# Raw scores in the dispatch rows, the normalisation at the reload, GpSimd adding the bias, and matmuls on constants ahead of the router

### What is the reference?

```python
def _L0_ffn_ref(hidden_states, router_weight, e_score_correction_bias, gate_up_proj, down_proj, shared_gate, shared_up, shared_down):
    E, K, H, I, SI = (32, 8, 128, 64, 256)
    CAP, LIMIT, SCALE = 256, 7.0, 2.5
    x = hidden_states.reshape(T, H)
    scores = jax.nn.sigmoid(x @ router_weight.T)
    _, idx = jax.lax.top_k(scores + e_score_correction_bias, K)
    w = jnp.take_along_axis(scores, idx, axis=1)
    w = w / (w.sum(-1, keepdims=True) + 1e-20) * SCALE
    # pos: how many earlier tokens chose the same expert; keep = pos < CAP
    # xe: the kept tokens of each expert, (E, CAP, H)
    gu = jnp.einsum('ech,eoh->eco', xe, gate_up_proj)
    h = silu(min(g, LIMIT)) * clip(u, -LIMIT, LIMIT)      # g, u: halves of gu
    ye = jnp.einsum('eci,ehi->ech', h, down_proj)
    # each token: the sum of its kept experts' rows of ye, each times its w
    shared = silu(hidden_states @ shared_gate.T) * (hidden_states @ shared_up.T) @ shared_down.T
    return routed + shared

x = x + 0.5 * _L0_ffn_ref(_layernorm(x), ...)       # stage 1
x = x + _L0_attn_ref(_layernorm(x), ...)            # stage 2, gated attention
x = x + 0.5 * _L0_ffn_ref(_layernorm(x), ...)       # stage 3
x = x + 0.5 * _L1_ffn_ref(_layernorm(x), ...)       # stages 4 to 6: top-1 experts,
x = x + _L1_attn_ref(_layernorm(x), ...)            # retention, top-1 experts
x = x + 0.5 * _L1_ffn_ref(_layernorm(x), ...)
```

### What was edited?

The table's rows now carry the raw scores instead of the normalised weights, stored once the sigmoids of a piece are done. The sum of a token's chosen scores is computed beside steps 4 to 7 of the expert loop, its reciprocal (times 1.25) beside step 8, and this factor multiplies the sums at the reload: VectorE does it within the addition for the even table, tile by tile, and ScalarE scales the odd table, tile by tile, ahead of VectorE's addition. GpSimd adds the bias in the front. TensorE runs matmuls of a constant with 512 columns: 8 ahead of its first wait, 2 after the transposes of each group, and 16 after the last router matmuls; their bank is read by nothing.

```diff
             self.sbuf(f"{n}_bf", [P, P], BF16) for n in ("upper", "later", "before"))
         self.earlier_bf, self.same_chunk_bf, self.next_expert_bf, self.next_set_bf = (
             self.sbuf(f"{n}_bf", [P, P], BF16) for n in ("earlier", "same_chunk", "next_expert", "next_set"))
+
+        self.filler_bf = self.sbuf("filler_bf", [P, BANK], BF16)
         self.tile_weight_bf = self.sbuf("tile_weight_bf", [P, SETS1], BF16)
         self.slot_number_bf = self.sbuf("slot_number_bf", [P, CAP], BF16)
         self.own_tile_size_bf = self.sbuf("own_tile_size_bf", [P, SET], BF16)
...
             nc.vector.memset(m.zeros[:], 0.0).then_inc(derived, 1)
             nc.vector.memset(m.ones_bf[:], 1.0).then_inc(derived, 1)
             nc.vector.memset(m.ones_row8[:], 1.0).then_inc(derived, 1)
+            nc.vector.memset(m.filler_bf[:], 1.0).then_inc(derived, 1)
             dve.wait_ge(const_loaded, 16)
             nc.vector.tensor_copy(m.identity_bf[:], m.c("identity")).then_inc(derived, 1)
             nc.vector.tensor_copy(m.upper_bf[:], m.c("upper")).then_inc(derived, 1)
...
 
         xn = s.sbuf("xn", [P, TILES, H])
         xn_t = s.sbuf("xn_t", [P, TOKENS])
-        scores, weights = (s.sbuf(n, [P, TILES, E0]) for n in ("scores", "weights"))
-        biased, rest = (s.sbuf(n, [P, PIECE, E0]) for n in ("biased", "rest"))
+        scores = s.sbuf("scores", [P, TILES, E0])
+        biased, rest = s.sbuf("biased", [P, 2, PIECE, E0]), s.sbuf("rest", [P, PIECE, E0])
         top = s.sbuf("top", [P, PIECE, TOPK])
-        total, inverse = (s.sbuf(n, [P, PIECE]) for n in ("total", "inverse"))
+
+        total, factor = (s.sbuf(n, [P, TILES]) for n in ("total", "factor"))
         picked = s.sbuf("picked", [P, TILES, E0], BF16)
 
         chosen, chosen_before = (s.sbuf(n, [P, E0, TILES], BF16) for n in ("chosen", "chosen_before"))
...
         gate_bank, up_bank = (m.banks[:, n, :].rearrange("p (c i) -> p c i", c=SI // P) for n in (5, 6))
         shared_bank = m.banks[:, 7, 0:UNIT * H]
 
+        filler_bank = m.banks[:, 4, :]
         dispatch = dram["dispatch0"]
         rows_dram = dispatch[0:TOKENS, :].rearrange("(n p) c -> p n c", p=P)
...
                 for half in range(HALVES):
                     sp.dma_start(down[I0 * half:I0 * half + I0, :, :], dram["L0_ffn_down"]).then_inc(expert_loaded, 16)
                 for n in range(PIECES):
-                    sp.wait_ge(weights_ready, ONE + n + 1)
-                    sp.dma_start(rows_dram[:, piece(n), H:ROW], weights[:, piece(n), :]).then_inc(rows_stored, 16)
+                    sp.wait_ge(scores_ready, ONE + PIECE // GROUP * (n + 1))
+                    sp.dma_start(rows_dram[:, piece(n), H:ROW], scores[:, piece(n), :]).then_inc(rows_stored, 16)
                 for table in sums_dram:
                     sp.dma_start(table, m.zeros[:, 0:H].unsqueeze(1).broadcast_to([P, TILES, H])).then_inc(sum_cleared, 16)
...
                     nc.vector.tensor_scalar(reached[:, g % 2, :], m.slot_number_bf[:], before[:, g:g + 1], None,
                                             ALU.is_gt).then_inc(reached_ready, 1)
 
-                wide = [P, PIECE, E0]
                 for n in range(PIECES):
-                    at = piece(n)
-                    dve.wait_ge(scores_ready, ONE + PIECE // GROUP * (n + 1))
-                    chained(nc.vector.tensor_tensor(biased[:], scores[:, at, :], bias[:].unsqueeze(1).broadcast_to(wide),
-                                                    ALU.add))
+                    dve.wait_ge(biased_ready, ONE + n + 1)
                     for t in range(PIECE):
-                        last = nc.vector.max(top[:, t, :], biased[:, t, :])
+                        last = nc.vector.max(top[:, t, :], biased[:, n % 2, t, :])
                     chained(last)
                     for t in range(PIECE):
-                        last = nc.vector.match_replace(rest[:, t, :], top[:, t, :], biased[:, t, :], -1e30)
+                        last = nc.vector.match_replace(rest[:, t, :], top[:, t, :], biased[:, n % 2, t, :], -1e30)
                     chained(last)
-                    nc.vector.tensor_tensor(picked[:, at, :], rest[:], biased[:], ALU.is_lt).then_inc(picked_ready, 1)
-                    dve.wait_ge(picked_ready, ONE + n + 1)
-
-                    chained(nc.vector.tensor_tensor(rest[:], picked[:, at, :], scores[:, at, :], ALU.mult))
-                    chained(nc.vector.tensor_reduce(total[:], rest[:], AX, ALU.add))
-                    if n == PIECES - 1:
-                        dve.wait_ge(counts_summed, ONE + 1)
-                        nc.vector.tensor_scalar(tile_count[:], count_bank, 1.0, None, ALU.mult).then_inc(count_ready, 1)
+                    nc.vector.tensor_tensor(picked[:, piece(n), :], rest[:], biased[:, n % 2], ALU.is_lt).then_inc(picked_ready, 1)
+                dve.wait_ge(counts_summed, ONE + 1)
+                nc.vector.tensor_scalar(tile_count[:], count_bank, 1.0, None, ALU.mult).then_inc(count_ready, 1)
+                dve.wait_ge(before_summed, ONE + 1)
+                nc.vector.tensor_scalar(before[:], before_bank, 1.0, None, ALU.mult).then_inc(before_ready, 1)
+                dve.wait_ge(before_ready, ONE + 1)
+                reach(0)
+
+                def add_scores(n):
+
+                    chained(nc.vector.tensor_tensor(rest[:], picked[:, piece(n), :], scores[:, piece(n), :], ALU.mult))
+                    chained(nc.vector.tensor_reduce(total[:, piece(n)], rest[:], AX, ALU.add))
+
+                def invert():
+
                     chained(nc.vector.tensor_scalar(total[:], total[:], 1e-20, None, ALU.add))
-                    chained(nc.vector.reciprocal(inverse[:], total[:]))
-                    if n == PIECES - 1:
-                        dve.wait_ge(before_summed, ONE + 1)
-                        nc.vector.tensor_scalar(before[:], before_bank, 1.0, None, ALU.mult).then_inc(before_ready, 1)
-                        dve.wait_ge(before_ready, ONE + 1)
-                        reach(0)
-                    nc.vector.scalar_tensor_tensor(weights[:, at, :], rest[:], 0.5 * ROUTED_SCALE,
-                                                   inverse[:].unsqueeze(2).broadcast_to(wide),
-                                                   ALU.mult, ALU.mult).then_inc(weights_ready, 1)
+                    chained(nc.vector.reciprocal(factor[:], total[:]))
+                    nc.vector.tensor_scalar(factor[:], factor[:], 0.5 * ROUTED_SCALE, None, ALU.mult).then_inc(factors_ready, 1)
 
                 def look_up(q):
...
                         activated(n + 1)
                     for q in PAIRS_BESIDE.get(n, ()):
                         look_up(q)
+                    if 4 <= n < 4 + PIECES:
+                        add_scores(n - 4)
+                    if n == 4 + PIECES:
+                        invert()
                     for k in UNITS_BESIDE.get(n, ()):
                         if k:
                             add_shared(k - 1)
...
                     step(n)
                 add_shared(UNITS - 1)
                 dve.wait_ge(x_updated, ONE + UNITS)
+                dve.wait_ge(factors_ready, ONE + 1)
                 for n in range(PIECES):
                     dve.wait_ge(reloaded[n], ONE + 16)
-                    nc.vector.tensor_tensor(m.x[:, piece(n), :], xn[:, piece(n), :], m.x[:, piece(n), :],
-                                            ALU.add).then_inc(x_updated, 1)
+                    for t in range(PIECE * n, PIECE * n + PIECE):
+                        last = nc.vector.scalar_tensor_tensor(m.x[:, t, :], xn[:, t, :], factor[:, t:t + 1], m.x[:, t, :],
+                                                              ALU.mult, ALU.add)
+                    last.then_inc(x_updated, 1)
                 dve.wait_ge(x_updated, ONE + UNITS + PIECES)
                 for n in range(PIECES):
-                    dve.wait_ge(reloaded_odd[n], ONE + 16)
+                    dve.wait_ge(odd_scaled, ONE + n + 1)
                     nc.vector.tensor_tensor(m.x[:, piece(n), :], odd_sums[:, piece(n), :], m.x[:, piece(n), :],
                                             ALU.add).then_inc(x_updated, 1)
                     dve.wait_ge(x_updated, ONE + UNITS + PIECES + n + 1)
...
                 gated(0)
                 for n in range(STEPS0):
                     step(n)
+                act.wait_ge(factors_ready, ONE + 1)
+                for n in range(PIECES):
+                    act.wait_ge(reloaded_odd[n], ONE + 16)
+                    for t in range(PIECE * n, PIECE * n + PIECE):
+                        last = nc.scalar.activation(odd_sums[:, t, :], odd_sums[:, t, :], ACT.Copy, scale=factor[:, t:t + 1])
+                    last.then_inc(odd_scaled, 1)
 
             @block.tensor
             def _(pe):
+
+                def fill(count):
+
+                    for _ in range(count):
```

(23 more changed lines are left out.)

### What does the profiler show before the change?

How to read it: one execution, slowest core, us unless ns; L and a number is a source line. 1 busy time by engine, 2 the same in 40 slices (tenths; PEclk the granted TensorE clock), 3 DMA queues, 4 the chain that set the end, 5 groups by cost and what they waited for, 6 DMA issues and landing times. The chain is left out here.

```text
span 1173.4 us, 24381 instructions
## 1 busy us (share of the span) xinstructions
PE 794.3 (68%) x8708; PEld 636.3 (54%) x8708; DVE 569.5 (49%) x1809; ACT 350.6 (30%) x891; POOL 598.1 (51%) x586
## 2 busy tenths in 40 slices
PE   2556766724969999847366766606788729779982
PEld 2544655622536666637245655506688618758872
DVE  7734422127646666579444312245544256645532
ACT  2311221103943343233111211102355414225551
POOL 0378888860036666400578888830477600027771
PEclk9999997665979999876557976755799959759997
DMA  7953333362000000008833333376111130241125
GB/s 232 230 123 46 46 49 45 44 111 73 1 1 2 0 0 0 2 1 224 221 47 44 48 46 46 41 159 221 44 53 53 43 80 1 76 173 48 53 50 158
DMA packets 115842, 86.01 MB, mean 73 GB/s; under 512 B 17778, under 2 KB 106100, under 8 KB 115124
## 3 DMA queue, kind: packets, MB, share of 16 engines
q1 hardware_dynamic: 86196, 55.89, 17.2%
q0 software_dynamic: 29568, 29.12, 14.5%
HBM read 50.70 MB, written 34.28 MB: 72 GB/s over the span
## 5 line engine op out<-in xcount | busy, mean ns | idle before, releaser
L841 POOL DMA_INDIRECT sum<-s_y,s_index x128 | 205.0, 1602 | 39.0 <-issue 35.7
L1473 POOL DMA_INDIRECT s_xs<-normed,s_source x78 | 77.7, 996 | 186.8 <-DVE s_target L1561 163.7
L820 POOL DMA_INDIRECT s_got<-dispatch,s_index x128 | 127.3, 995 | 49.1 <-issue 35.7
L1487 POOL DMA_INDIRECT token_out<-s_y,s_target x78 | 77.6, 995 | 38.5 <-DVE s_y L1582 19.6
L572 DVE TENSOR_TENSOR s_y<-banks,s_weight 128x512 f32<-128x512 f32 x32 | 22.1, 691 | 153.1 <-POOLq L838 132.3
L1636 ACT ACTIVATE s_h_t<-banks,s_current 128x128 f32<-128x128 f32 x312 | 88.7, 374 | 4.6 <-PE banks L1734 4.0
L1748 PE MATMUL banks<-s_experts,s_h_t 128*128 x624 | 84.4, 278 | 2.7 <-DVE s_y L1582 2.7
L1734 PE MATMUL banks<-s_xs_t,s_current 128*128 128x128 f32 x624 | 84.3, 279 | 0.0
L1734 PEld LDWEIGHTS banks<-s_xs_t,s_current 128*128 128x128 f32 x624 | 80.9, 201 | 0.4
L1748 PEld LDWEIGHTS banks<-s_experts,s_h_t 128*128 128x128 f32 x624 | 75.8, 191 | 3.9 <-issue 3.4
L743 PE MATMUL banks<-s_gate_up,s_got_t 128*128 128x128 f32 x256 | 57.2, 393 | 22.0 <-ACT s_got_t L638 22.0
(11 more groups left out here) (276 smaller groups left out, 1821.9 us busy)
## 6 DMA issues: line engine op xcount, KB each, us to landing
sum<-zeros SPq DMA_DIRECT2D x4, 2048.0 KB, 13.1
s_experts<-in_L_ffn_in SPq DMA_DIRECT2D x2, 2068.0 KB, 9.7
s_gate_up<-in_L_ffn_gate_up SPq DMA_DIRECT2D x2, 2048.0 KB, 9.3
dispatch<-s_xn SPq DMA_DIRECT2D x8, 512.0 KB, 9.0
s_down<-in_L_ffn_down SPq DMA_DIRECT2D x4, 1024.0 KB, 11.2
s_xn<-sum SPq DMA_DIRECT2D x8, 512.0 KB, 6.2
s_xn_t<-sum SPq DMA_DIRECT2D x8, 512.0 KB, 6.9
normed<-s_xn SPq DMA_DIRECT2D x8, 512.0 KB, 3.8
```

What stands on the lines that cost most here:

```text
L820: pool.indirect_dma_start(got[:, step % RING, n % GROUP, :], None, dispatch, bass.IndirectOffsetOnAxis(ap=index[:, n:n + 1], axis=0)).then ...
L841: pool.indirect_dma_start(sums[expert % 2], bass.IndirectOffsetOnAxis(ap=index[:, c:c + 1], axis=0), y[:, step % 2, c % GROUP, :], None, c ...
L1473: pool.indirect_dma_start(xs[:, n % XRING, :], None, normed, bass.IndirectOffsetOnAxis(ap=source[:, n:n + 1], axis=0)).then_inc(gathered[n ...
L1487: pool.indirect_dma_start(dram["token_out"], bass.IndirectOffsetOnAxis(ap=target[:, n:n + 1], axis=0), y[:, n % RING, :], None).then_inc(r ...
```

### How long did it take before?

| | |
|---|---|
| runs | 1178.17 us median, 1174.6 to 1179.72 |
| profiled execution | 1175.21 us, its span 1173.4 us |
| busy, share of the span | PE 68%, PEld 54%, DVE 49%, ACT 30%, POOL 51% |
| stage 1, routed | 16.2 to 277.2 us; first gather 50.90, last scatter 254.64, last statistics end 277.2 |
| stage 3, routed | 533.2 to 794.6 us; first gather 567.92, last scatter 772.06 |
| L841 POOL scatter into the sums | x128, 205.0 us busy, 1602 ns each |
| L820 POOL gather | x128, 127.3 us busy, 995 ns each |
| L940 POOL tensor_tensor, 128x512 f32 | x32, 1049 ns each |
| L716 PE, bf16, 256 columns | 390 ns each |
| ACT L1138, 128x128 f32, one | 0.28 us |
| granted clock | 285 to 289 us: 0.50; 289 to 292 us: 0.97; 550 to 600 us: 0.50; 20 to 40 us: 1.00 |

### Did it help?

The kernel needs nearly the same time, 0.19% more.

Over 20 runs each the changed kernel takes 1177.46 us (median) and the kernel before 1176.61 us; the ratio is 1.0019, with a 95% interval of 1.0010 to 1.0028. By that ratio the change made the kernel 0.2% slower, some 2 us, where 6.6 us less were forecast; the two medians differ by only 0.85 us. The changed kernel's times fall into two groups, 14 from 1175.6 to 1178.9 us with a mean of 1177.2 and six from 1180.3 to 1183.0, and no execution of the second group was profiled. The profiled execution of the changed kernel has a span of 1174.4 us, against 1173.4.

The account below looks back on a forecast made before the run. VectorE (4.90 us a piece) and TensorE (about 4.9 us) were taken to share the front's bound. First gather 5.3 us earlier, reload plus 2.0 us: net 3.3 us a stage, 6.6 in two, giving 1171.5 us, range 1163 to 1184.

Parts of the forecast that it names:

- The clock would rise and hold: Routed front, TensorE: eight matmuls at the start raise the clock; a group takes about 1.85 us instead of 2.45.
- a clock that stays low: Routed front, TensorE: if the clock does not rise, constant matmuls of about 0.42 us lengthen each group by 0.85 us.
- VectorE would be rid of 2.1 us a piece: Routed front: VectorE loses bias, product, reduction, reciprocal and weights, about 2.1 us of 4.90 a piece; 2.8 us stay.
- GpSimd's addition of the bias: Routed front, last piece: GpSimd's addition takes 0.6 us in place of 0.42.
- The raw scores would be stored long before the index: End of the front: raw scores are stored long before, so the first gather no longer waits and starts 5.3 us earlier.
- the wait for the weights: First gather: it waited for the weights, about 0.9 us behind the index; this wait would go.
- The loop would move as a block with its first gather: Expert loop: it is GpSimd's, indirect DMAs 0.3 us apart, so it moves as a block with its first gather.
- The reload would cost 2.0 us a stage: Reload at stage end: ScalarE's eight scalings, about 2 us, precede VectorE's first odd addition, adding 2.0 us.
- The forecast's slower end: Whole kernel: if the clock stays low, each stage loses about 9 us, 1196 us; chance 0.19 slower by over 0.5%.

### Why was the prediction wrong?

The forecast was 1171.5 us, faster by 6.6 us, and the kernel became slower: the ratio of 20 runs each is 1.0019 (1.0010 to 1.0028). The main cause is that the front's gain was held up in the stores of the scores, which the DMA queue issued late behind other loads while the DMA engines were full (a busy share of 0.95 to 1.20 from 28 to 48 us), and that the scaling at the reload, which has nothing to hide behind, was paid in full. In the traces the first index comes 6.1 us earlier in each routed stage, the last scatter only 1.3 and 1.9 us earlier, and the reload takes 2.9 and 2.8 us longer. With the old reload put back into the changed kernel, the routed sums left unnormalised, that stretch is as short as before again to 0.4 us; the ratio to the kernel before was 1.0013 (0.9989 to 1.0036) in one series and 0.9972 (0.9954 to 0.9991) in a second, together some 3.7 us less than with the change (an estimate). With the 2 MB load of `gate_up` issued behind the stores of the scores it is 0.9954 (0.9931 to 0.9977), 7.6 us less.

**The clock would rise and hold, a group taking 1.85 us instead of 2.45.** Right. The groups are 1.71 us apart, and eight router matmuls take 0.97 us where they took 1.75. In stage 3 the granted clock of the front rose from 0.53 to 0.87. In the kernel before, TensorE was busy through nearly the whole front (19.21 us of the 20 from 20 to 40 us) and its router matmuls still took 1.75 us for eight. What the forecast took for fillers under a clock that stays low, 0.85 us for two, is what the first two pairs of stage 1 took in the kernel before with the fillers alone (21.48 to 22.33 and 23.19 to 24.04 us).

**VectorE would be rid of 2.1 us a piece, and both cuts were needed.** Right. The bias, product, reduction, reciprocal and weights are gone from the front, and 2.7 to 2.9 us of VectorE's work stay for each piece, where 2.8 was forecast. The matmuls on constants alone in the kernel before gave a ratio of 1.0003 (0.9985 to 1.0020), with VectorE's pieces still 4.90 us apart. With the matmuls on constants taken out of the changed kernel, the kernel took about 2.2 us more (ratio 1.0038, 1.0021 to 1.0054), with the marks of the last piece 5.3 us later and the first gather 1.4 us later. GpSimd's addition of the bias took 0.73 us where 0.6 was forecast, and did not matter.

**The raw scores would be stored long before the index, so that the first gather starts 5.3 us earlier.** This step failed first. The gather started 2.0 and 2.7 us earlier, although the index came 6.1 us earlier and not 4.5. One term of the 5.3 us was never there: some 0.9 us for the wait for the weights, read from a first gather that starts 0.9 us behind the end of the index. With `gate_up` moved behind the stores the index alone releases the first gather of stage 1, and it still starts 0.9 us behind it (46.23 us against 45.32). In the kernel before, the weights had landed 0.5 us ahead of the gather; in the changed kernel the gather follows the landing of the last store by 0.3 us. So the weights did not hold it, though the profile names them. The last scores were ready at 36.0 us, the fourth store of them was issued by 46.3 us, and the gather started at 49.2 us, 4.9 us behind the end of the index, 4.0 us more than the hand-over takes. With the matmuls on constants taken out the last scores were ready 5.6 us later in the stage, and the last store of them was issued 30.1 us after its start instead of 29.8: what held the last store was the queue, not the scores. The page before already showed a DMA share of nine tenths in the slice from 29 to 59 us, and its trace has the queue at work on the stores and loads of this front from 21.1 to 48.6 us, with 11.6 us of that waiting for weights; the scores do away with this waiting, not with the rest. How long one issue takes is not fixed. The detail by line, duration of one issue minimum, median and maximum in ns, first for the stores of the scores in the changed kernel, then for a store of four times the bytes in stages 4 and 6 of the kernel before, where nothing is issued beside it from 800 to 806 us (share of the DMA engines 0.69 from 800 to 804 us, 198 GB/s):

```profile
L465 SPq DMA_DIRECT2D dispatch<-s_scores x8: 582/1458/9123, 33.6 to 560.8; - x8
```

```profile
L1445 SPq DMA_DIRECT2D normed<-s_xn x8: 359/363/402, 800.1 to 1022.9; - x8
```

An issue that takes 0.36 us there took up to 9.1 us here. Windows of stage 1 in the changed kernel, whose last two columns are the busy share of the DMA engines and GB/s:

```profile
28.00:36.00 8.00, 1.00 1.20 324
36.00:40.00 4.00, 1.00 0.98 209
40.00:44.00 4.00, 1.00 0.95 196
44.00:48.00 4.00, 0.50 1.01 154
```

The engines are full throughout, with a share of 0.95 to 1.20. From 28 to 36 us they move 4203 packets, 78 of them under 512 bytes, at 324 GB/s; from 44 to 48 us 4222 packets, 4061 of them under 512 bytes (a row of scores has 128), at 154 GB/s. From 36 to 44 us it is 202 GB/s with 217 packets, 119 of them under 512 bytes, so the size of the packets is not shown to be all of it. In the kernel before they had slack in 44 to 48 us, a share of 0.65, while the queue waited for weights:

```profile
44.00:48.00 4.00, 1.00 0.65 87
```

That the load ahead was the cause is shown by moving `gate_up` behind the stores: the last store was then issued 3.6 and 2.8 us earlier in the stage, though just one issue of 0.5 us had gone from ahead of it. That the queue stalls because the engines are full is argued from the share of about 1.0; what is shown is that the load ahead delays it.

**The loop would move as a block with its first gather.** This failed as well, by less: of 2.0 and 2.7 us at the gather 1.3 and 1.9 us reached the last scatter. The 4 MB of clearings stand right behind the scores in the queue, so they too were issued 2.6 and 3.3 us earlier in the stage and ran beside the gathers. The rows of step 0 landed only 1.4 and 1.6 us earlier, and the indices computed after them released a later gather, whose wait grew from 0.81 to 1.56 us in stage 1 and from 1.00 to 1.82 us in stage 3: this is about all that was lost between the gather and the last scatter. With the clearings held until those rows had landed, the rows came at 55.6 us instead of 59.7 and that wait was gone, 0.30 us like between any two gathers; the kernel then lost more by clearing late, with a ratio of 1.0061 (1.0042 to 1.0080).

**The reload would cost 2.0 us a stage.** The mechanism was right and the size too small: 2.9 and 2.8 us. ScalarE's scalings take 0.387 us each and are 0.293 us apart (9.46 us for 32), so the eight of a piece take 2.4 us, not 2.0, and VectorE's first odd addition starts 2.55 us behind the first scaling (267.88 less 265.33). The odd sums also landed about 0.4 us later in stage 1. VectorE's tile-wise additions take 8.49 us for 32, against 1.23 us for each whole piece before, 4.9 us in four. They run until 266.2 us, 0.9 us past the landing of the first odd sums, so ScalarE's scaling was the later of the two, but not by much: taking it out alone would leave VectorE's part, which was not tried.

**What the sum becomes.** The forecast took 10.6 us for the two fronts and gave back 4; the traces have 3.2 us and 5.7 us, together 2.5 us more. Of the 9.1 us between the two sums 5.8 us were missed at the first gathers, 1.6 us in the loop and 1.7 us at the reload. The forecast's slower end was tied to a clock that stays low, and came about with a clock that rose.

### What carries over to other kernels?

When a chain of arithmetic in front of a transfer is shortened, follow the data through the queue as well: list what is issued ahead of the store, look at the DMA share of the stretch, and compare the duration of one issue there with one in a quiet stretch. A large load that nobody needs yet belongs behind small stores that release the next phase; here that one move was worth 7.6 us in the changed kernel, more than the change was forecast to bring (in the kernel before it was not tried). Where the profile names the last of several waits, compare it with a run in which another one releases: what it names may have cost nothing, as here the weights, since the first gather starts 0.9 us behind the index whether they are named or the index is. Work moved from a stretch with hidden time to one where transfers and one engine already alternate is paid in full, here 2.9 and 2.8 us a stage, and small operations tile by tile cost more there than large ones: 8.49 us for 32 additions with the factor, against 4.9 us for four whole pieces without it.

### What did the runs show of the hardware that was not expected?

The time that the sync queue needs to issue one store ranged from 0.36 us, with a share of the DMA engines of 0.69 from 800 to 804 us, to 9.1 us, with one of 0.95 to 1.20 from 28 to 48 us, for stores of 128 KB to 512 KB with as many rows each. TensorE stayed at its slow rate, 1.75 us for eight router matmuls, through some 20 us of a front in which it was busy almost without a gap (19.21 of 20 us), and eight matmuls of 512 columns ahead of it, 3.57 us, with two more in each group, had the front at the fast one, 0.97 us, from its first transposes on, although 1.05 us of idle time lay between. That was so in both routed stages of the changed kernel, but not each time: with the same front and `gate_up` moved, the first four transposes of stage 1 took 1.11 us together instead of 0.66, the first eight router matmuls were fast at 0.99 us, and the last scores were ready after 20.8 us, not 19.5. The timed runs of the changed kernel spread more than those of the kernel before (1175.6 to 1183.0 us beside 1173.8 to 1179.7), with six of 20 above 1180 us, and without those six the mean would be 1177.2 beside 1176.6 us. So part of the 0.2% comes from executions that no profile shows.
